# A vision tower on one core: the gates' products with the third expert biases go into four banks, ahead of the first group's third layer and behind the second group's layer one

## Chip, cores and metric

The kernel runs on one core of one Trainium2 chip. The metric is the device time of one execution in microseconds, the median over runs. TensorE is called PE below, VectorE DVE, ScalarE ACT, GpSimd POOL; PSUM has eight banks of 128x512 float32, written here as `ps[:, 0]` to `ps[:, 7]`.

## What is computed

All arithmetic is float32. A 64x64x64x1 input goes through a four-layer Fourier operator, then one attention block with a layer norm, then a mixture of six experts (two chosen per token) and a second layer norm. The change lies in the last part, which the reference writes so:

```
rh = relu(features @ router_w1 + router_b1)
expert_logits = softmax(rh @ router_w2 + router_b2)
top_w, top_i = top_k(expert_logits, 2);  routing_weights = softmax(top_w)
h1 = relu(einsum('bsd,edh->bseh', features, expert_w1) + expert_b1)
h2 = relu(einsum('bseh,ehf->bsef', h1, expert_w2) + expert_b2)
expert_out = einsum('bsef,efo->bseo', h2, expert_w3) + expert_b3
combined = sum over the two chosen of routing_weights * expert_out
h = layernorm(h + combined)
```

The third bias is not added per expert: since the gates are zero for the four experts that are not chosen, `gates @ expert_b3` gives the biases' share of `combined` for a token in one small product, and that share is added to the residual.

## The kernel before

The program is written by hand, engine by engine: each engine has one block of instructions in a fixed order, and all dependencies between engines are semaphore waits (`wait_ge`). Each engine executes its block in order. The four Fourier layers take the time up to about 1027 us, attention and the first layer norm the time up to about 1080 us, and the router and the experts the rest.

The tokens' features lie as `N1` (128 x 2048, tokens on the partitions) and transposed as `N1T`. After the router's logits (L700) the experts are worked through in eight groups n = 0 to 7 of 512 tokens each. For a group PE does:

- layer one (L711): three products of 512 columns, one per pair of experts p, alternating between banks 0 and 1. ACT takes each out with bias and ReLU (L892) into `H1[p]`.
- layer two (L717): three products of 512 columns, banks 2 and 3, taken out by ACT (L895) into `H2[p]`.
- layer three (L736): three sets of four products of 128 columns, in banks 4, 5 and 6, for p = 0, 1, 2. DVE takes them out: for each expert it multiplies the bank by the gate of that expert (L1229, six instructions per group), sums over the experts (L1235), adds the residual (L1236), and makes the layer norm (L1238 to L1243, ACT's square root L908, then `out_3`, L1220 and L1221, two groups later). From there 16 output transfers leave.

The gates themselves are made on DVE and ACT while PE does group 0: DVE's chain L1178 to L1203 with two exponentials of ACT inside (L898, and L901, which ACT does after group 0's layer two). Its end is semaphore `gate`.

Then, in group 1 between layer two and layer three, PE does the bias products: it waits for `gate`, transposes the gates (two transposes, L722, into bank 7), ACT copies them out (L904, `gateT`), and PE multiplies them by `EB3`, the third biases laid out in blocks, in four products of 512 columns (L729). All four go into bank 7, so product k waits (`nb_sb`) until DVE has added product k-1 to `N1` (L1210):

```
for k in range(4):
    if k:
        pe.wait_ge(T["nb_sb"], k)
    mm(ps[:, 7, :], gateT[...k // 2...], EB3[...k % 2...]).then_inc(T["nb_ps"], 1)
```

On DVE these four additions stand behind the gates and ahead of group 0's L1229; so nothing of layer three is taken out before they are done. Layer three of group n waits for `l3_rd` of group n-1 (its banks read), and layer three of group 0 waits for nothing but `H2`. Matrix names in the profile are those of the buffers, which are shared: `fws` holds `N1T`, `N1` and other things, `RT` the gates, `H` the gated products and `H2`, `Z` is `H1`, `so` the layer norm's statistics.

Of the kernel before, what the change touches and what calls it, by code (L numbers as in the profile page):

```python
# [9 lines left out]
ALU = mybir.AluOpType  # L10
# [138 lines left out]
def program(nc, x, fw, w12, pT, small, ew, const, out):  # L149
    with ExitStack() as ctx:  # L150
# [3 lines left out]
        def sem(name):  # L154
            return ctx.enter_context(nc.semaphore(name))

        ps = ctx.enter_context(nc.psum_tensor("ps", [128, 8, 512], F32))
# [3 lines left out]
        def K(name):  # L161
            a, w = AT[name]
            return cs[:, a:a + w]

        def W(name):
            a, w = SAT[name]
            return sm[:, a:a + w]
# [104 lines left out]
        N1, N1T, T0, T1 = [Ff[:, NT * i:NT * i + NT] for i in range(4)]  # L272
# [12 lines left out]
        EB3 = Hf[0:96, 4 * NT:4 * NT + 16 * D]  # L285
        gateT = RT[:].rearrange("p a b c d e -> p (a b c d e)")[0:96, 1152:1408]
        st = sb("st", 4, 32)
        so = sb("so", 4, 8, 4)
        gt = RT[:].rearrange("p a b c d e -> p (a b c d e)")[:, 0:6 * 32 * E].rearrange("p (a b c) -> p a b c", a=6, b=32)
# [12 lines left out]
        T = {n: sem("t_" + n) for n in names}  # L302
# [64 lines left out]
        def _(pe):  # L367
            mm = pe.matmul
# [8 lines left out]
            for l in range(L):  # L377
                a = mm(ps[0:32, 0, 4 * l:4 * l + 4], W("w2n")[0:32, 32 * l:32 * l + 32], W("q1T")[0:32, :], start=True, stop=True)
# [7 lines left out]
            for w, name in enumerate(("Wq", "Wqs", "Wk", "Wks", "Wv")):  # L386
                for i in range(2):
                    a = mm(ps[64 * i:64 * i + 64, 3, 64 * w:64 * w + 64], W("WqcT" if w < 2 else "WkvcT")[0:64, :], W(name)[0:64, :], start=True, stop=True)
# [6 lines left out]
            for j in range(4):  # L395
                for k in range(4):
                    c = 512 * j + 128 * k
                    a = pe.transpose(ps[:, j, 128 * k:128 * k + 128], XN[:, c:c + 128], K("ident"))
                a.then_inc(e_pe, 1)
            for j in range(4):  # L400
                pe.wait_ge((e_act, e_dve)[j % 2], j // 2 + 1)
                a = mm(ps[64 * (j % 2):64 * (j % 2) + 64, 4 + j // 2, :], K("x_col"), XNT[:, 512 * j:512 * j + 512], start=True, stop=True)
                if j % 2:
                    a.then_inc(e_pe, 1)
            for j in range(2):
                pe.wait_ge((e_act, e_dve)[j], 3)
                for k in range(4):
                    a = pe.transpose(ps[:, 6 + j, 128 * k:128 * k + 128], US[:, j, 128 * k:128 * k + 128], K("ident"))
# [4 lines left out]
            for j in range(2):  # L413
                a = mm(ps[0:112, 6, 0:384], K("x_row")[:, 112 * j:112 * j + 112],
                       UX[:, NKY * j:NKY * j + NKY, :].rearrange("p a b -> p (a b)"), start=(j == 0), stop=(j == 1))
# [4 lines left out]
            for k in range(K6):  # L420
                a = pe.transpose(ps[:, 7, 48 * k:48 * k + 48], xs[:, k], K("ident")[0:48, 0:48])
# [132 lines left out]
            for l in range(L - 1):  # L554
# [3 lines left out]
                n = l * BP  # L558
# [7 lines left out]
                with pe.Fori(0, BP - 2) as t:  # L566
                    n = l * BP + t
# [7 lines left out]
                n = l * BP + (BP - 2)  # L575
# [4 lines left out]
                n = l * BP + (BP - 1)  # L580
# [6 lines left out]
            n = l * BP  # L587
# [8 lines left out]
            with pe.Fori(2, BP - 1) as t:  # L596
                n = l * BP + t
# [4 lines left out]
            n = l * BP + BP - 1  # L602
# [64 lines left out]
            for j in range(4):  # L667
                pe.wait_ge(T["qk_mul"], 13 + j)
                for k in range(4):
                    c = 512 * j + 128 * k  # L670
                    a = mm(ps[:, j, 128 * k:128 * k + 128], XTT[:, c:c + 128], wb[:, 4, :], start=True, stop=True)
# [27 lines left out]
            for g in range(16):  # L699
                a = mm(ps[:, 7, 12 * g:12 * g + 12], RHS[0:64, 128 * g:128 * g + 128], wr2[0:64].rearrange("p a b -> p (a b)"), start=True, stop=True)  # L700
            a.then_inc(T["lg_ps"], 1)
            pe.wait_ge(T["t_load"], 16 * 13)

            for n in range(8):
                i, j = n // 4, n % 4
                r = slice(64 * i, 64 * i + 64)
                for p in range(3):
                    m = 3 * n + p
                    if m >= 2:
                        pe.wait_ge(T["l1_sb"], m - 1)  # L710
                    mm(ps[:, m % 2, :], ew1[r, 128 * p:128 * p + 128], N1T[r, 512 * j:512 * j + 512], start=True, stop=True).then_inc(T["l1_ps"], 1)  # L711
                for p in range(3):
                    m = 3 * n + p
                    pe.wait_ge(T["l1_sb"], m + 1)
                    if m >= 2:
                        pe.wait_ge(T["l2_sb"], m - 1)
                    mm(ps[:, 2 + m % 2, :], ew2[:, 128 * p:128 * p + 128], H1[p], start=True, stop=True).then_inc(T["l2_ps"], 1)  # L717
                if n == 1:

                    pe.wait_ge(T["gate"], 1)  # L720
                    for k in range(2):
                        a = pe.transpose(ps[0:96, 7, 128 * k:128 * k + 128], gt[:, 0].rearrange("p a b -> p (a b)")[:, 96 * k:96 * k + 96], K("ident"))  # L722
                    a.then_inc(T["gt_ps"], 1)
                    pe.wait_ge(T["gt_sb"], 1)
                    pe.wait_ge(T["eb3_rdy"], 1)
                    for k in range(4):
                        if k:
                            pe.wait_ge(T["nb_sb"], k)
                        mm(ps[:, 7, :], gateT[:, 128 * (k // 2):128 * (k // 2) + 128], EB3[:, 512 * (k % 2):512 * (k % 2) + 512],  # L729
                           start=True, stop=True).then_inc(T["nb_ps"], 1)  # L730
                for p in range(3):
                    pe.wait_ge(T["l2_sb"], 3 * n + p + 1)
                    if n:
                        pe.wait_ge(T["l3_rd"], 3 * n - 2 + p)
                    for k in range(4):
                        a = mm(ps[:, 4 + p, 128 * k:128 * k + 128], H2[p][:, 128 * k:128 * k + 128], ew3[:, 128 * p:128 * p + 128],  # L736
                               start=True, stop=True)
                    a.then_inc(T["l3_ps"], 1)


        @block.scalar
        def _(act):
# [64 lines left out]
            with act.Fori(0, L - 1) as l:  # L807
# [5 lines left out]
                with act.Fori(0, BP - 2) as t:  # L813
                    n = l * BP + t
# [4 lines left out]
                n = l * BP + (BP - 1)  # L819
# [7 lines left out]
            n = (L - 1) * BP  # L827
            zt_last_copy(n)
            with act.Fori(0, BP // 2 - 1) as t:
                for u in range(2):  # L830
                    n = (L - 1) * BP + 2 * t + u
# [3 lines left out]
            n = (L - 1) * BP + BP - 2  # L835
# [49 lines left out]
                act.wait_ge(T["rh_ps"], j + 1)  # L885
                act.activation(RHS[0:64, 512 * j:512 * j + 512], ps[0:64, 4 + j, :], ACT.Relu, bias=W("rb1")[0:64, :]).then_inc(T["rh_sb"], 1)

            def hidden(n):

                for p in range(3):  # L890
                    act.wait_ge(T["l1_ps"], 3 * n + p + 1)
                    act.activation(H1[p], ps[:, (3 * n + p) % 2, :], ACT.Relu, bias=W("eb1")[:, p:p + 1]).then_inc(T["l1_sb"], 1)  # L892
                for p in range(3):
                    act.wait_ge(T["l2_ps"], 3 * n + p + 1)
                    act.activation(H2[p], ps[:, 2 + (3 * n + p) % 2, :], ACT.Relu, bias=W("eb2")[:, p:p + 1]).then_inc(T["l2_sb"], 1)  # L895

            act.wait_ge(T["lg_sh"], 1)
            act.activation(gt[:, 1], gt[:, 0], ACT.Exp).then_inc(T["lg_exp"], 1)  # L898
            hidden(0)
            act.wait_ge(T["g_dif"], 1)  # L900
            act.activation(gm[:, 3], gm[:, 2], ACT.Exp).then_inc(T["g_exp"], 1)  # L901
            hidden(1)
            act.wait_ge(T["gt_ps"], 1)
            cp(gateT, ps[0:96, 7, 0:256]).then_inc(T["gt_sb"], 1)  # L904
            for n in range(2, 8):
                hidden(n)
                act.wait_ge(T["lo_v"], n - 1)
                act.activation(so[:, 2, n - 2], so[:, 1, n - 2], ACT.Sqrt).then_inc(T["lo_std"], 1)  # L908
            for n in range(6, 8):
# [5 lines left out]
        def _(ve):  # L915
# [9 lines left out]
            tt, ts, cp = ve.tensor_tensor, ve.tensor_scalar, ve.tensor_copy  # L925
# [18 lines left out]
            for xr in range(4):  # L944
                a = ts(S0[:, xr, :], K("gy_row"), comp[:, 2:3], gxp[:, xr:xr + 1], ALU.mult, ALU.add)
# [8 lines left out]
            for j in range(2):  # L954
                ve.wait_ge(e_pe, 7 + j)
                src = ps[:, 6 + j, :].rearrange("p (k h m) -> p k h m", k=4, h=2)
                for h in range(2):
                    a = cp(dst[:, j, h], src[:, :, h, 0:48].rearrange("p k (o m) -> p k o m", o=2))
# [8 lines left out]
            for t in range(BP):  # L967
                a = ts(PSEL[:, 128 * t:128 * t + 128], pb, K("of_pair")[:, t:t + 1], None, ALU.mult)
# [65 lines left out]
            with ve.Fori(0, L - 1) as l:  # L1034
# [10 lines left out]
                with ve.Fori(0, BP - 2) as t:  # L1045
                    n = l * BP + t
# [7 lines left out]
                n = l * BP + (BP - 2)  # L1054
# [6 lines left out]
                n = l * BP + (BP - 1)  # L1061
# [8 lines left out]
            n = l * BP  # L1070
# [4 lines left out]
            with ve.Fori(1, BP // 2) as t:  # L1075
                for u in range(2):
                    n = l * BP + 2 * t + u
# [4 lines left out]
            n = l * BP + BP - 1  # L1082
# [122 lines left out]
            gate = lg.rearrange("p (h i) e -> p h i e", i=2)  # L1205

            for k in range(4):
                c = slice(512 * k, 512 * k + 512)
                ve.wait_ge(T["nb_ps"], k + 1)
                a = tt(N1[:, c], N1[:, c], ps[:, 7, :], ALU.add).then_inc(T["nb_sb"], 1)  # L1210
            n1v = N1.rearrange("p (h i d) -> p h i d", i=2, d=D)
            y1v = Y1.rearrange("p (h i d) -> p h i d", i=2, d=D)
            ov = OUT.rearrange("p (h i d) -> p h i d", i=2, d=D)
# [9 lines left out]
            for n in range(8):  # L1223
                i, j = n // 4, n % 4
                for p in range(3):
                    ve.wait_ge(T["l3_ps"], 3 * n + p + 1)
                    pv = ps[:, 4 + p, :].rearrange("p (h e d) -> p e h d", e=2, d=D)
                    for e in range(2):
                        a = tt(gp[:, 2 * p + e], pv[:, e], gate[:, 4 * j:4 * j + 4, i, 2 * p + e].unsqueeze(2).to_broadcast([128, 4, 64]), ALU.mult)  # L1229
# [210 lines left out]
```

## Time and profile before

| | |
|---|---|
| median of 3 runs | 1189.37 us (1188.35 to 1192.56) |
| profiled execution, its time | 1189.78 us |
| its span, first to last instruction | 1188.0 us |
| PE busy in the span | 1062.7 us (89%) |
| DVE busy | 888.9 us (75%) |
| ACT busy | 594.5 us (50%) |
| mean granted clock of TensorE | 0.951 |

The profile is one execution. Its views are: a page of totals; the chain of work that ended last (followed back from the last instruction, each piece being the work that released the next); the timeline of an engine, in which each row says how long the engine sat idle before it and who ended that; the waits; and windows, which give each engine's busy time and the granted clock of TensorE in a stretch. A granted clock of 1.00 is 2.4 GHz, 0.50 is 1.2 GHz. The span and the time differ by 1.8 us here, which lie around the program's instructions.

### The profile page before, as it was taken

The numbers are of one execution on the slowest core, as the hardware profiler recorded it, in microseconds if no ns is written. First come the engines' busy times: TensorE is split into PE (matmuls) and PEld (weight loads), VectorE is DVE, ScalarE is ACT, GpSimd is POOL, SyncE is SP. The second block draws the span as 40 slices with busy tenths as digits, with TensorE's granted clock in tenths as the row PEclk, the third lists the DMA queues.
The fourth block names the chain that finished last, engine by engine and source line by source line (L and its number), as shares of the span: only waits on it lengthen the run. The fifth ranks groups of instructions, "written<-read, shape, count | busy, mean of one in ns | idle before, by whom it ended". The sixth has DMA issues, their size and how long they took to land.

```text
span 1188.0 us, 87606 instructions
## 1 busy us (share of the span) xinstructions
PE 1062.7 (89%) x40142; PEld 650.9 (55%) x40142; DVE 888.9 (75%) x1354; ACT 594.5 (50%) x1135; POOL 203.2 (17%) x276
## 2 busy tenths in 40 slices
PE   4779999999769999999769999999779999878895
PEld 2555555555455555555445555555456666554353
DVE  3738888888637888888637888888637777594597
ACT  1544555555334555555334555555347778433252
POOL 0000045414000111111000111111013333320000
PEclk9889999999989999999989999999879999996798
DMA  6005600030000300000000300000000000000000
GB/s 239 2 4 67 75 0 0 0 159 0 4 4 1 159 0 0 0 0 0 3 4 1 159 0 0 0 0 0 3 7 4 0 0 0 8 2 0 1 12 25
DMA packets 41736, 27.95 MB, mean 24 GB/s; under 512 B 39752, under 2 KB 40904, under 8 KB 41160
## 3 DMA queue, kind: packets, MB, share of 16 engines
q1 hardware_dynamic: 41672, 26.97, 8.0%
q8 instruction: 55, 0.90, 0.3%
q14 instruction: 9, 0.07, 0.0%
HBM read 25.92 MB, written 1.05 MB: 23 GB/s over the span
## 4 chain that ended last, share of the span: by engine, by line
PE 83%; DVE 6%; issue 4%; ACT 2%; POOL 0%; DVEq 0%; ACTq 0%; POOLq 0%
PE ps L439 12%; PE ps L474 12%; PE ps L455 12%; PE ps L515 11%; PE ps L485 10%; PE ps L502 9%; PE ps L529 4%; PE ps L548 4%; PE ps L711 2%; PE ps L717 2%; PE ps L736 2%; ACT R L777 1%; PE ps L620 1%; DVE RT L992 1%; PE ps L649 1%
## 5 line engine op out<-in xcount | busy, mean ns | idle before, releaser
L777 ACT ACTIVATE R<-ps 128x512 f32<-128x512 f32 x384 | 203.7, 625 | 183.3 <-PE ps L474 183.3
L992 DVE STREAM_TRANSPOSE RT<-R 128x1024 f32<-128x1024 f32 x192 | 237.7, 1239 | 29.2 <-ACT R L777 22.8
L1282 POOL COPY Zs<-Z 128x288 f32 (+1 forms) x128 | 92.1, 719 | 692.5 <-PE ps L439 634.3
L439 PEld LDWEIGHTS ps<-w1c,Zs 64*32 64x32 f32 x12288 | 132.8, 107 | 98.8 <-issue 98.1
L1003 DVE STREAM_TRANSPOSE UT<-ps 128x512 f32<-128x512 f32 x192 | 186.1, 1042 | 0.0
L455 PE MATMUL ps<-cs,Zt 64*64 64x64 f32 x8192 | 156.7, 226 | 9.0 <-issue 5.6
L439 PE MATMUL ps<-w1c,Zs 64*32 64x64 f32 x12288 | 155.1, 229 | 10.5 <-POOL Zs L1282 7.3
L455 PEld LDWEIGHTS ps<-cs,Zt 64*64 64x64 f32 x8192 | 138.9, 139 | 45.6 <-issue 40.7
L474 PE MATMUL ps<-V,cs 25*64 25x512 f32 x2048 | 147.3, 625 | 2.1 <-DVE G L1014 0.7
L515 PE MATMUL ps<-RT,qs 128*32 128x256 f32 x2048 | 137.6, 383 | 7.7 <-DVE RT L992 3.1
L771 ACT COPY V<-ps 128x512 f32<-128x512 f32 x192 | 105.1, 601 | 78.5 <-PE ps L455 78.5
L502 PEld LDWEIGHTS ps<-cs,UT 32*64 32x64 f32 x9216 | 105.9, 131 | 43.7 <-issue 43.6
L485 PE MATMUL ps<-R,cs 64*32 64x512 f32 x1536 | 124.6, 689 | 3.1 <-ACT R L777 3.1
L1020 DVE TENSOR_TENSOR H<-H,ps 128x144 f32 (+1 forms) x192 | 86.3, 502 | 54.0 <-PE ps L529 54.0
L502 PE MATMUL ps<-cs,UT 32*64 32x48 f32 x9216 | 118.0, 228 | 3.7 <-DVE UT L1003 2.3
L474 PEld LDWEIGHTS ps<-V,cs 25*64 25x64 f32 x2048 | 34.1, 132 | 107.4 <-issue 103.9
L515 PEld LDWEIGHTS ps<-RT,qs 128*32 128x32 f32 x2048 | 61.4, 108 | 45.3 <-issue 14.3
L789 ACT COPY X<-ps 128x288 f32<-128x288 f32 x96 | 38.4, 400 | 88.8 <-PE ps L502 88.8
L983 DVE COPY Zt<-ps 128x384 f32<-128x384 f32 x96 | 51.9, 540 | 25.1 <-PE ps L439 25.1
L1008 DVE TENSOR_TENSOR XT<-ps,X 128x288 f32<-128x288 f32 x96 | 44.0, 458 | 35.6 <-ACT X L789 35.3
L1014 DVE TENSOR_TENSOR G<-G,ps 128x256 f32 (+1 forms) x128 | 52.9, 414 | 17.7 <-PE ps L515 17.7
L548 PE MATMUL ps<-H,fws 64*64 64x64 f32 x2304 | 44.2, 233 | 21.4 <-issue 16.8
(181 smaller groups left out, 1050.4 us busy)
## 6 DMA issues: line engine op xcount, KB each, us to landing
fws<-in_fw SPq DMA_DIRECT2D x4, 4608.0 KB, 13.7
fws<-in_x SPq DMA_DIRECT2D x64, 64.0 KB
out<-fws SPq DMA_DIRECT2D x16, 64.0 KB, 2.1
cs<-in_const SPq DMA_DIRECT2D x1, 825.5 KB, 7.4
sm<-in_small SPq DMA_DIRECT2D x1, 435.0 KB, 5.1
fws<-in_ew SPq DMA_DIRECT2D x12, 16.0 KB
R<-in_ew SPq DMA_DIRECT2D x1, 192.0 KB
pbd<-in_pT SPq DMA_DIRECT2D x4, 0.4 KB
```

The costliest lines, as they stand in the source:

```text
L439: a = mm(ps[q:q + 32, 4 + kyp, 64 * k:64 * k + 64], Zs[r, k, b, :], w1c[r, ri].rearrange("p c s -> p (c s)"), start=True, stop=True)
L455: a = mm(ps[64 * h:64 * h + 64, bank + b, 64 * j:64 * j + 64], Zt[r, c:c + 2].rearrange("p g k -> p (g k)"), K("row_inv")[r, :], start=Tru ...
L474: a = mm(ps[64 * j:64 * j + 64, g, :], K("col_inv")[32 * g:32 * g + 25, :], vv[32 * g:32 * g + 25, j], start=True, stop=True)
L485: a = mm(ps[32 * g:32 * g + 32, 6 + j, :].rearrange("p (w g x) -> p w g x", w=16, x=2), K("col_fwd")[r, :], R[r, i, 16 * h:16 * h + 16].re ...
L502: a = mm(ps[64 * h:64 * h + 64, (1, 6, 2, 7)[g], 48 * kg:48 * kg + 48], UT[r, m:m + 2, :].rearrange("p a c -> p (a c)"), K("row_fwd")[r, 4 ...
L515: a = mm(ps[32 * xt:32 * xt + 32, 0, 0:256], qs[:, v].rearrange("p a b -> p (a b)"), RT[:, :, :, xt, v, :], start=(v == 0), stop=(v == 1))
L548: a = mm(ps[q:q + 64, 2 * (d % 2) + o, 64 * s:64 * s + 64], fws[r, NKX * k + kxi].rearrange("p a b -> p (a b)"), H[r, k, kxi].rearrange("p ...
L771: cp(V[:, b, :], ps[:, bank + b, :]).then_inc(v_ready, 1)
L777: act.activation(r_part(g), ps[:, g, :].rearrange("p (w a x) -> p w a x", w=4, x=2), ACT.Relu).then_inc(r_ready, 1)
L992: ve.transpose(RT[:, i].rearrange("p a b c d -> p (a b c d)"), R[:, i].rearrange("p a b c -> p (a b c)")).then_inc(rt_ready, 1)
L1003: ve.transpose(UT[:, :, 16 * j:16 * j + 16].rearrange("p m c -> p c m"), ps[:, 6 + j, :].rearrange("p (c x) -> p c x", x=32)).then_inc(ut_ ...
L1282: po.tensor_copy(Zs[:, :, :, 0:NKX], Z[:, :, :, bass.ds(t, 1), :].rearrange("p k x a i -> p k (a i) x")).then_inc(zs_ready, 1)
```

## The change

On PE, the order of groups 0 and 1 is changed, and the four products go into banks 4 to 7, one each, with no wait between them. On ACT the gates' copy moves ahead of group 1's layer-two activations. On DVE the order stays; the additions read banks 4 to 7. Layer three of group 0 gets a wait for the addition that read its bank.

```diff
+            def experts_3(n):
                 for p in range(3):
                     pe.wait_ge(T["l2_sb"], 3 * n + p + 1)
                     if n:
                         pe.wait_ge(T["l3_rd"], 3 * n - 2 + p)
+                    else:
+                        pe.wait_ge(T["nb_sb"], p + 1)
                     for k in range(4):
...
+            experts_1(0)
+            experts_2(0)
+            experts_1(1)
+
+            pe.wait_ge(T["gate"], 1)
+            for k in range(2):
+                a = pe.transpose(ps[0:96, 7, 128 * k:128 * k + 128], gt[:, 0].rearrange("p a b -> p (a b)")[:, 96 * k:96 * k + 96], K("ident"))
+            a.then_inc(T["gt_ps"], 1)
+            pe.wait_ge(T["gt_sb"], 1)
+            pe.wait_ge(T["eb3_rdy"], 1)
+            for k in range(4):
+                mm(ps[:, 4 + k, :], gateT[:, 128 * (k // 2):128 * (k // 2) + 128], EB3[:, 512 * (k % 2):512 * (k % 2) + 512],
+                   start=True, stop=True).then_inc(T["nb_ps"], 1)
+            experts_3(0)
+            experts_2(1)
+            experts_3(1)
+            for n in range(2, 8):
+                experts_1(n)
+                experts_2(n)
+                experts_3(n)
...
-            hidden(1)
+            hidden_1(1)
             act.wait_ge(T["gt_ps"], 1)
             cp(gateT, ps[0:96, 7, 0:256]).then_inc(T["gt_sb"], 1)
+            hidden_2(1)
...
                 ve.wait_ge(T["nb_ps"], k + 1)
-                a = tt(N1[:, c], N1[:, c], ps[:, 7, :], ALU.add).then_inc(T["nb_sb"], 1)
+                a = tt(N1[:, c], N1[:, c], ps[:, 4 + k, :], ALU.add).then_inc(T["nb_sb"], 1)
```

The order on PE before, from group 0's last layer-two product to the start of group 1's layer three (L736 is layer three, L722 the gates' transposes, L729 the bias products, `H` and `RT` in L729 are `EB3` and `gateT`):

```order
L717 MATMUL ps<-Z,fws 128x512 [waits t_l2_sb,t_l1_sb]
L736 MATMUL ps<-fws,H 128x128 [waits t_l2_sb]
...
L711 MATMUL ps<-fws,R 128x512 [waits t_l1_sb] x3
L717 MATMUL ps<-Z,fws 128x512 [waits t_l2_sb,t_l1_sb] x3
L722 MATMUL ps<-cs,RT 96x128 [waits t_gate]
L722 MATMUL ps<-cs,RT 96x128
L729 MATMUL ps<-H,RT 128x512 [waits t_eb3_rdy,t_gt_sb]
L729 MATMUL ps<-H,RT 128x512 [waits t_nb_sb] x3
L736 MATMUL ps<-fws,H 128x128 [waits t_l3_rd,t_l2_sb]
```

The same place on PE in the changed kernel, whose line numbers differ (L711 is still layer one, L719 is layer two, L739 the transposes, L744 the bias products, L729 is now layer three):

```order
L719 MATMUL ps<-Z,fws 128x512 [waits t_l2_sb,t_l1_sb]
L711 MATMUL ps<-fws,R 128x512 [waits t_l1_sb] x3
L739 MATMUL ps<-cs,RT 96x128 [waits t_gate]
L739 MATMUL ps<-cs,RT 96x128
L744 MATMUL ps<-H,RT 128x512 [waits t_eb3_rdy,t_gt_sb]
L744 MATMUL ps<-H,RT 128x512 x3
L729 MATMUL ps<-fws,H 128x128 [waits t_nb_sb,t_l2_sb]
...
L719 MATMUL ps<-Z,fws 128x512 [waits t_l2_sb,t_l1_sb] x3
L729 MATMUL ps<-fws,H 128x128 [waits t_l3_rd,t_l2_sb]
```

The transposes and the products have moved ahead of group 0's layer three and group 1's layer two, and three waits for `nb_sb` have gone from the products to group 0's layer three. On ACT the gates' copy (L904 before, L921 in the changed kernel) stood here before, behind group 1's layer two (L895):

```order
L901 ACTIVATE gm<-gm 128x32 [waits t_g_dif]
L892 ACTIVATE Z<-ps,sm 128x512 [waits t_l1_ps] x3
L895 ACTIVATE H<-ps,sm 128x512 [waits t_l2_ps] x3
L904 COPY RT<-ps 96x256 [waits t_gt_ps]
L892 ACTIVATE Z<-ps,sm 128x512 [waits t_l1_ps] x3
```

and stands there now (L918 is the exponential, L906 layer one, L911 layer two):

```order
L918 ACTIVATE gm<-gm 128x32 [waits t_g_dif]
L906 ACTIVATE Z<-ps,sm 128x512 [waits t_l1_ps] x3
L921 COPY RT<-ps 96x256 [waits t_gt_ps]
L911 ACTIVATE H<-ps,sm 128x512 [waits t_l2_ps] x3
L906 ACTIVATE Z<-ps,sm 128x512 [waits t_l1_ps] x3
```

The copy has moved ahead of three activations; nothing else on ACT has changed its place.

## Rows read from the trace of the kernel before

**Rows 1.** The page: busy us, share of the span, instructions of an engine.
```profile
PE 1062.7 (89%) x40142; PEld 650.9 (55%) x40142; DVE 888.9 (75%) x1354; ACT 594.5 (50%) x1135; POOL 203.2 (17%) x276
```

**Rows 2.** The chain that ended last, pieces in time: start, us, what.
```profile
1097.14 2.68 PE ps L736 x24
1099.82 2.95 PE ps L711 x6
1102.77 1.91 PE ps L717 x4
...
1104.70 1.11 PE ps L717 x2
...
1106.83 1.14 PE ps L729 x2
...
1117.84 5.46 PE ps L736 x24
1123.30 3.08 PE ps L711 x6
...
1172.66 2.69 PE ps L736 x24
```

**Rows 3.** Timeline of PE, bias products: start, us, what, idle before and releaser.
```profile
1109.17 1.43 PE L729 MATMUL ps<-H,RT 96*128 96x512 f32 x2 [1.22 <-DVE fws L1210]
1111.37 2.08 PE L729 MATMUL ps<-H,RT 96*128 96x512 f32 x2 [0.78 <-DVE fws L1210]
1114.22 2.07 PE L729 MATMUL ps<-H,RT 96*128 96x512 f32 x2 [0.78 <-DVE fws L1210]
1117.84 2.48 PE L736 MATMUL ps<-fws,H 128*128 128x128 f32 x10 [1.54 <-DVE H L1229]
```

**Rows 4.** Timeline of ACT, group 1.
```profile
1100.91 0.69 ACT L892 ACTIVATE Z<-ps,sm 128x512 f32<-128x512 f32 x1 [2.92 <-PE ps L711]
1101.77 0.69 ACT L892 ACTIVATE Z<-ps,sm 128x512 f32<-128x512 f32 x1 [0.17 <-PE ps L711]
...
1105.83 0.69 ACT L895 ACTIVATE H<-ps,sm 128x512 f32<-128x512 f32 x1 [0.42 <-PE ps L717]
1106.42 0.36 ACT L904 COPY RT<-ps 96x256 f32<-96x256 f32 x1
```

**Rows 5.** Timeline of DVE: end of the gates, additions, layer-three reads.
```profile
1099.63 0.36 DVE L1203 TENSOR_TENSOR RT<-RT 128x192 f32<-128x192 f32 x1
1108.43 0.69 DVE L1210 TENSOR_TENSOR fws<-fws,ps 128x512 f32<-128x512 f32 x1 [8.43 <-PE ps L729]
...
1116.94 2.08 DVE L1229 TENSOR_TENSOR H<-ps,RT 128x256 f32<-128x256 f32 x6
1119.05 2.78 DVE L1235 TENSOR_REDUCE H<-H 128x256 f32<-128x1536 f32 x1
...
1124.43 2.07 DVE L1229 TENSOR_TENSOR H<-ps,RT 128x256 f32<-128x256 f32 x6
...
1131.96 2.07 DVE L1229 TENSOR_TENSOR H<-ps,RT 128x256 f32<-128x256 f32 x6
...
1140.02 2.07 DVE L1229 TENSOR_TENSOR H<-ps,RT 128x256 f32<-128x256 f32 x6
...
1173.59 2.54 DVE L1229 TENSOR_TENSOR H<-ps,RT 128x256 f32<-128x256 f32 x6
```

**Rows 6.** Windows: length, busy PE, PEld, DVE, ACT, POOL (instructions), clock, DMA.
```profile
1054.00:1058.00 4.00, 1.22 (x13) 0.86 (x10) 3.83 (x8) 2.96 (x7) 0.00 (x0) 1.00 0.00 0
...
1086.00:1096.00 10.00, 10.00 (x17) 4.27 (x17) 6.24 (x18) 3.11 (x5) 0.00 (x0) 0.50 0.00 0
...
1106.00:1110.00 4.00, 1.97 (x5) 0.60 (x4) 0.69 (x1) 0.78 (x2) 0.00 (x0) 0.98 0.01 2
...
1110.00:1123.00 13.00, 9.90 (x29) 6.19 (x28) 7.87 (x14) 0.00 (x0) 0.00 (x0) 0.50 0.01 1
...
1140.00:1175.00 35.00, 34.96 (x150) 19.49 (x149) 33.01 (x69) 16.98 (x29) 0.00 (x0) 1.00 0.06 16
```

More of the change, by code:

```diff
@@ L702, in _, with experts_1 @@
             pe.wait_ge(T["t_load"], 16 * 13)
-            for n in range(8):
+            def experts_1(n):
                 i, j = n // 4, n % 4
@@ L711, in _, with experts_2 @@
                     mm(ps[:, m % 2, :], ew1[r, 128 * p:128 * p + 128], N1T[r, 512 * j:512 * j + 512], start=True, stop=True).then_inc(T["l1_ps"], 1)
+            def experts_2(n):
                 for p in range(3):
@@ L717, in _ @@
                     mm(ps[:, 2 + m % 2, :], ew2[:, 128 * p:128 * p + 128], H1[p], start=True, stop=True).then_inc(T["l2_ps"], 1)
[L718 to L730, printed above, removed]
+            def experts_3(n):
                 for p in range(3):
@@ L886, in _, with hidden_1 @@
                 act.activation(RHS[0:64, 512 * j:512 * j + 512], ps[0:64, 4 + j, :], ACT.Relu, bias=W("rb1")[0:64, :]).then_inc(T["rh_sb"], 1)
-            def hidden(n):
+            def hidden_1(n):
                 for p in range(3):
@@ L892, in hidden, with hidden_2 @@
                     act.activation(H1[p], ps[:, (3 * n + p) % 2, :], ACT.Relu, bias=W("eb1")[:, p:p + 1]).then_inc(T["l1_sb"], 1)
+            def hidden_2(n):
                 for p in range(3):
@@ L898, in _ @@
             act.activation(gt[:, 1], gt[:, 0], ACT.Exp).then_inc(T["lg_exp"], 1)
-            hidden(0)
+            hidden_1(0)
+            hidden_2(0)
             act.wait_ge(T["g_dif"], 1)
             act.activation(gm[:, 3], gm[:, 2], ACT.Exp).then_inc(T["g_exp"], 1)
-            hidden(1)
+            hidden_1(1)
             act.wait_ge(T["gt_ps"], 1)
             cp(gateT, ps[0:96, 7, 0:256]).then_inc(T["gt_sb"], 1)
+            hidden_2(1)
             for n in range(2, 8):
-                hidden(n)
+                hidden_1(n)
+                hidden_2(n)
                 act.wait_ge(T["lo_v"], n - 1)
```

## The prediction

> **What bounds the kernel now.** I read the page first. PE is busy 89% of the span and DVE 75% [rows 1]; that is a mean over stages, so it says only that PE is the one to look at. The change touches nothing before about 1097 us, so the next view is the chain that ended last, from there on. Its pieces are PE's, one behind the other, with one hole: from the end of the first bias product (1106.83 + 1.14 = 1107.97) to 1117.84, where group 1's layer three starts [rows 2]. In that hole PE and DVE take turns. PE's timeline shows it: before products 1, 2 and 3 PE sat idle 1.22, 0.78 and 0.78 us, each time released by DVE's addition L1210, and 1.54 us before layer three, released by DVE's L1229 [rows 3]. DVE for its part sat idle 8.43 us before the first addition [rows 5]. So here neither engine is the bound; the single bank is.
>
> Behind the hole PE is the bound: between 1140 and 1175 it is busy 34.96 of 35 us, DVE 33.01 [rows 6], and the chain is PE's to the end of group 7's layer three (1172.66 + 2.69 = 1175.35) [rows 2]. What remains after it is DVE's last group and the last transfer, and it follows at a fixed distance. So a microsecond that PE gains before group 2 is a microsecond of the kernel's time, as long as DVE keeps up.
>
> The windows show a second price of the hole. The granted clock is 0.98 in 1106:1110, during which PE was busy 1.97 of 4 us, and 0.50 (1.2 GHz) over all of 1110:1123 [rows 6]. Products 2 and 3 took 2.08 and 2.07 us instead of the 1.14 of the first [rows 2, 3], and group 1's layer three 5.46 instead of group 0's 2.68 [rows 2]. The half clock thus costs (2.07 - 1.14) + (2.08 - 1.14) + about 0.3 in product 1 (1.43) + 2.78 = 4.9 us; the turns themselves make the rest.
>
> **The change, step by step.** Everything up to 1097.14, the end of group 0's layer two, is the same in both orders. I lay the new order from there, with before's durations at full clock.
>
> 1. Group 1's layer one: 2.95 us [rows 2], ends 1100.09. Its inputs are long there, and ACT keeps its usual distance.
> 2. Gates. `gate` is complete at 1099.63 + 0.36 = 1099.99 [rows 5], 0.1 us ahead of PE's need. The wait costs nothing in this trace, but by 0.1 us only; behind it in PE's queue now stand group 0's layer three and all that follows. DVE's chain and ACT's exponential inside it stand at unchanged places, so that time holds.
> 3. Transposes and copy. Before, PE's last layer-two product ended at 1105.81 (1104.70 + 1.11), ACT's last activation started 1105.83, the copy 1106.42 for 0.36, and the first product started 1106.83 [rows 2, 4]: 1.02 us from one to the other, set by ACT, with the transposes under the activation. The new place looks the same, with a layer-one activation in front of the copy: the first product starts at 1100.09 + 1.02 = 1101.11. If the transposes don't fit under the activation it is some tenths more; I take 0 and keep 0.5 for the range.
> 4. Four products into four banks. The first takes 1.14 [rows 2]; a 512-column product behind another one at full clock comes 0.86 later (ACT is released at 1100.91 and 1101.77 by two of layer one) [rows 4]. 1.14 + 3 x 0.86 = 3.72, so they end at 1104.83. DVE adds each beside the next product: 0.69 us against 0.86 [rows 5]. No row shows such an addition beside a product into another bank. The bounds are 0, and each of three additions stalling PE in full, 3 x 0.69 = 2.1 us; I take 0, since DVE's reads of layer three take the same 2.07 us per six when PE works on other banks [rows 5].
> 5. Group 0's layer three, now waiting for the additions: the first is over at about 1103.4 even with the 0.41 us that DVE took before its first one (1107.97 + 0.41 gives 1108.4 [rows 2, 5]), the third by 1104.9, while banks 4 and 6 are wanted at 1104.8 and 1106.6. So no wait: 2.68 us, ends 1107.51. It is not extra work: the 2.68 at 1097.14 has moved here.
> 6. Group 1's layer two, 3.02 (1.91 + 1.11), ends 1110.53; its layer three, 2.68 at full clock, ends 1113.21 [rows 2].
>
> At that point before stood at 1123.30, the start of group 2's layer one [rows 2]. PE is 10.1 us earlier, 4.9 of them from the clock and 5.2 from the turns.
>
> **Does DVE keep up?** The last read of a group ends 0.77 us behind PE (1173.59 + 2.54 = 1176.13 against 1175.36) [rows 2, 5]. So group 0's sum L1235 starts at about 1108.3 instead of 1119.05. From there to group 1's reads are 5.38 us (1124.43 - 1119.05), to group 2's 7.53, and to each further one 8.06 (1140.02 - 1131.96) [rows 5]: 1108.3 + 5.4 + 7.5 + 5 x 8.06 = 1161.5 for group 7's reads. PE lets them start at 1173.59 - 10.1 = 1163.5. DVE has 2 us in hand, so PE's gain arrives whole. ACT has more room still (16.98 of 35 us) [rows 6].
>
> Sum: the profiled execution's time of 1189.78 less 10.1 is 1179.7. The median of the runs lies 0.4 below that execution, which gives 1179.3; I say 1179.5.
>
> **What the clock may do** is the largest unknown. In the new order PE has one idle of about 0.8 us (from the transposes' end to 1101.11) where it had five. Stretches with much more idle kept the full clock: in 1054:1058 PE was busy 1.22 of 4 us at 1.00 [rows 6]. Against this stands that 1106:1110 with 1.97 busy was followed by the fall. The new stretch 1099 to 1103 would have 3.2 busy of 4, so I take no fall.
>
> The Trainium skill (TensorE: Matmul & The Clock Gate, section "A second HAM failure mode: psum-queue depth-cycling") speaks against a kernel whose PE cycles through PSUM banks with short idles between groups of matmuls: the clock then goes back and forth between its two levels. This trace agrees for the old order, with 0.50 in 1110:1123 behind idles of 0.8 to 1.2 us; for the new one the rule would let the fall come again behind the one idle that is left, which is the first rival. The Trainium skill (the same page, section "Part 4: PE-mode transpose") adds that transposes don't count as busy for the clock; no row here shows them apart.
>
> **Rivals.**
>
> - *The clock falls in the new order too*, behind the wait for the gates' copy. For it: the half clock that came after 1106:1110, and one more spell of 10 us (1086:1096) in which PE was busy throughout [rows 6], so a spell outlasts its cause. Against: the single idle. Price: in the new order PE is dense, so a spell of 10 to 13.6 us costs half of itself, 5.0 to 6.8. The gain is 3.3 to 5.1: 1184.3 to 1186.1, say 1185. Chance 0.13. The same size comes out if, in most runs of the old kernel, the clock doesn't fall where it did in the profiled one; then the gain is the turns' 5.2.
> - *DVE or PE is held by something unseen*: the additions stall the products (2.1), the transposes stick out (0.5), DVE loses more than its 2 us. The gain is 7.5 to 8.5: 1181 to 1182. Chance 0.10; a mild form of the forecast.
> - *The gates' wait takes the place of the turns, and the kernel is slower.* The wait for `gate` on PE now has group 0's layer three and group 1's layer two behind it as well, and DVE waits for both. PE arrives at 1100.09 and the gate comes at 1099.99; each microsecond by which it came later would cost one. It is a loss of over 0.5% only if the gate comes after 1100.1 + 10.1 + 6 = 1116. DVE's chain is fully laid out in the trace and none of its parts moves, so nothing supplies 16 us: 1196 if it did. Chance 0.02.
> - *No change*: DVE is the real bound from group 1 on and PE only waits differently. Against it the 2 us in hand; DVE's pace of 8.06 would have to be above PE's of 2.95 + 1.91 + 1.11 + 2.68 = 8.65 us a group [rows 2, 5]. 1189. Chance 0.03.
>
> **How the numbers follow.** Forecast, 1178 to 1181: 0.72; rivals 0.13, 0.10, 0.02, 0.03. The predicted time is the forecast's, 1179.5. The range has to leave out no more than 0.2: forecast and the second rival hold 0.82, and I take in the lower edge of the first, since the clock is the term I know least, so 1177.5 to 1184.5. The bound for faster is 0.5%, or 5.95 us, about what a measurement of this kernel can tell from no change: below 1183.4. Forecast and second rival lie there, with a part of the first: 0.86. Within 0.5%: 0.12. Slower: 0.02.
>
> **What the changed profile would show.** Right: four products 0.86 apart with no idle between them; one idle of PE of 0.7 to 1.1 us before the first, released by ACT's copy; additions 0.7 to 0.9 apart; granted clock 1.00 from 1097 to the end of group 7's layer three; group 1's layer three in 2.7 us; group 2's layer one starting near 1113.2; PE's chain unbroken to about 1165.3, and DVE's reads of groups 1 to 3 back to back. Wrong: a window of 0.50 after 1100 (first rival), PE idle with DVE's L1229 as releaser in later groups (DVE bound), or idle with the gates' last operation as releaser (third).

## The result and the profile after

The changed kernel took 1177.72 us in the median of 4 runs (1175.07 to 1177.91), the kernel before 1188.86 in 4 runs (1187.83 to 1192.56): a ratio of 0.9901, 95% interval 0.9876 to 0.9926. The gain is 11.1 us by the two medians and 11.8 us by the ratio, where 10.1 were forecast. The median lies just inside the range of 1177.5 to 1184.5, but the ratio puts the changed kernel at about 1177.1 (0.9901 x 1188.86), 0.4 us below it. Timed again with 6 runs against 27 runs of before, the ratio was 0.9918 (0.9896 to 0.9939), 9.7 us.

The profiled execution took 1175.07 us (span 1173.2). Line numbers have moved: L719 is layer two, L739 the transposes, L744 the bias products, L729 on PE layer three; on DVE L1229 is the addition, L1248 the layer-three reads, L1254 the sum. The chain that ended last, from the end of group 0's layer two, answers to [rows 2]:

```profile
1092.87 2.97 PE ps L711 x6
1095.86 0.69 ACT Z L906
1096.54 0.26 ACT RT L921
...
1096.85 3.70 PE ps L744 x8
1100.55 2.68 PE ps L729 x24
1103.23 1.72 PE ps L719 x4
1104.96 1.10 PE ps L719 x2
1106.06 2.68 PE ps L729 x24
1108.74 2.95 PE ps L711 x6
```

The hole of [rows 2, 3] is gone. What is left of it are ACT's two operations between PE's pieces, an activation and the gates' copy. PE's timeline gives the idle in it, 0.66 us, released by the copy:

```profile
1095.77 0.42 PE L739 MATMUL ps<-cs,RT 128*96 128x128 f32 x2
1096.85 3.70 PE L744 MATMUL ps<-H,RT 96*128 96x512 f32 x8 [0.66 <-ACT RT L921]
```

This is DVE's timeline, to be read against [rows 5]. The four additions run beside the products: the first three one behind the other (1.97 us), the fourth after an idle of 0.17 us that the last product ended. Group 0's sum starts 5.6 us after the first addition (1098.45 to 1104.06), where before it was 10.6 us (1108.43 to 1119.05). From group 5 on the reads take 2.54 us:

```profile
1095.35 0.36 DVE L1222 TENSOR_TENSOR RT<-RT 128x192 f32<-128x192 f32 x1
1098.45 1.97 DVE L1229 TENSOR_TENSOR fws<-fws,ps 128x512 f32<-128x512 f32 x3 [2.74 <-PE ps L744]
1100.59 0.69 DVE L1229 TENSOR_TENSOR fws<-fws,ps 128x512 f32<-128x512 f32 x1 [0.17 <-PE ps L744]
1101.48 2.54 DVE L1248 TENSOR_TENSOR H<-ps,RT 128x256 f32<-128x256 f32 x6 [0.20 <-PE ps L729]
1104.06 2.82 DVE L1254 TENSOR_REDUCE H<-H 128x256 f32<-128x1536 f32 x1
...
1133.13 2.35 DVE L1248 TENSOR_TENSOR H<-ps,RT 128x256 f32<-128x256 f32 x6
...
1141.60 2.54 DVE L1248 TENSOR_TENSOR H<-ps,RT 128x256 f32<-128x256 f32 x6
```

The windows (columns as in [rows 6]) show the clock at 1.00 and PE busy 60.92 of 61 us from the products to the start of group 7's layer three at 1157.81; in 1158:1161, where that ends, the clock is 1.00 too. The second row is the wait for the gates' copy, with PE busy 3.34 of 4 us:

```profile
1097.00:1158.00 61.00, 60.92 (x256) 34.05 (x257) 56.12 (x109) 27.98 (x44) 0.00 (x0) 1.00 0.04 9
...
1093.00:1097.00 4.00, 3.34 (x9) 1.08 (x9) 1.80 (x6) 3.02 (x6) 0.00 (x0) 1.00 0.00 0
```

The stretch that the change touches runs from PE's end of group 0's layer two to its start of group 2's layer one. On PE's timeline it was 1096.98 to 1123.23 before, 26.25 us, and is 1092.80 to 1108.67 now, 15.87: 10.4 us. But this execution is 14.7 us shorter than the profiled one of before. The other 4.3 us lie ahead of the changed stretch, where both kernels have the same instructions on PE: group 0's layer one starts at 1082.36 instead of 1087.06, which is 4.7 us, and group 0 itself gives 0.5 of them back. A part of the 4.7 can be seen in the windows: in 65:80, where layer 0 begins, the clock was at its upper level here and partly at 1.2 GHz before. After:

```profile
65.00:80.00 15.00, 8.83 (x434) 6.26 (x434) 3.07 (x7) 5.72 (x12) 2.03 (x3) 1.00 0.02 4
```

Before:

```profile
65.00:80.00 15.00, 11.19 (x433) 7.66 (x422) 3.87 (x7) 6.30 (x12) 2.02 (x3) 0.77 0.02 4
```

### The profile page after: what moved, and what is told of

Same layout as the page of the kernel before. It is cut to its first block, busy times and chain, and to the rows that moved or that the text cites. A ratio compares the mean times of both kernels' runs of the same rounds, so it can differ in the third digit from the quotient of the medians.

```text
span 1173.2 us, 87609 instructions
## 1 busy us (share of the span) xinstructions
PE 1054.4 (90%) x40142; PEld 648.5 (55%) x40142; DVE 889.8 (76%) x1354; ACT 594.3 (51%) x1135; POOL 202.9 (17%) x276
## 4 chain that ended last, share of the span: by engine, by line
PE 83%; DVE 5%; issue 4%; ACT 2%; POOL 0%; DVEq 0%; ACTq 0%; POOLq 0%
PE ps L474 12%; PE ps L439 12%; PE ps L455 12%; PE ps L515 11%; PE ps L485 10%; PE ps L502 9%; PE ps L529 4%; PE ps L548 4%; PE ps L711 2%; PE ps L719 2%; PE ps L729 2%; ACT R L791 1%; PE ps L620 1%; DVE RT L1011 1%; PE ps L649 1%
## 5 line engine op out<-in xcount | busy, mean ns | idle before, releaser
L548 PE MATMUL ps<-H,fws 64*64 64x64 f32 x2304 | 45.0, 238 | 20.3 <-issue 15.7
```

The source lines that it names most:

```text
L548: a = mm(ps[q:q + 64, 2 * (d % 2) + o, 64 * s:64 * s + 64], fws[r, NKX * k + kxi].rearrange("p a b -> p (a b)"), H[r, k, kxi].rearrange("p ...
```

## The experiments

The table holds seven further measurements; the kernel before was profiled once more as well. It gives each one's time and ratio with its interval, beside two numbers from its trace: the stretch defined above, and the tail from the start of PE's last layer three to the end of the span, which grows when DVE lags. "Gain" is what stretch and tail together are below before's 26.25 + 15.50. Between the two, PE takes 49.14 or 49.15 us in every version and 49.27 in the first profile of before, because the half clock lasted into group 2 there; these 0.13 us are not in the column.

| kernel | median us (runs) | ratio to before | stretch | tail | gain in the trace |
|---|---|---|---|---|---|
| whole change, again | 1177.06 (6) | 0.9918 (0.9896 to 0.9939) | 15.87 | 15.48 | 10.4 |
| new order, one bank | 1183.65 (12) | 0.9978 (0.9960 to 0.9997) | 22.31 | 15.44 | 4.0 |
| old order, four banks | 1179.55 (10) | 0.9944 (0.9926 to 0.9961) | 17.93 | 16.45 | 7.4 |
| before, holes filled | 1183.49 (12) | 0.9980 (0.9964 to 0.9997) | 21.51 | 16.43 | 3.8 |
| change, gates 3.1 us late | 1183.01 (12) | 0.9971 (0.9956 to 0.9986) | 21.69 | 15.48 | 4.6 |
| change, gates earlier | 1176.54 (6) | 0.9908 (0.9889 to 0.9927) | 15.13 | 15.48 | 11.1 |
| the same, idles before the router filled | 1175.89 (6) | 0.9900 (0.9877 to 0.9923) | 15.13 | 15.42 | 11.2 |

The kernel before, in the runs beside the first four, had a median of 1186.28 (27 runs, 1180.86 to 1191.13), beside the others 1186.49 (17 runs, 1181.98 to 1190.42). No interval in the table reaches 1, so each version is faster than before, though those of the second and fourth row end at 0.9997. Stretch and tail come from one execution each.

### The whole change again

> The whole change once more, timed more closely. My theory: the change is worth 10.1 us on the executions' own scale (5.2 from the turns between TensorE and VectorE, 4.9 from the half clock), and the 1 to 2 us beyond it that the first measurement showed are differences in the clock in the four layers ahead of the change. Then the ratio comes to 0.9915 (10.1 of 1189) or within 0.001 of it, the stretch from the end of group 0's layer two to the start of group 2's layer one takes 15.9 us as in the first profile (before: 26.2), and the start of group 0's layer one differs from execution to execution by some microseconds. Rival: the change itself is worth 11.5 to 12; then the ratio is 0.990 again, and the stretch behind group 2 must be shorter too, which the first profile doesn't show.

The ratio was 0.9918, and the stretch took 15.87 us, to the hundredth that of the first profile. Group 0's layer one started at 1087.68 in this execution, 5.3 us later than in the first profile of the same program, and the execution took 1180.39. The trace of the changed stretch is the same, so the difference is ahead of it. The rival, a change worth 11.5 to 12, would need a shorter stretch or tail; neither is there. The timing alone doesn't exclude it: its ratio of 0.990 lies in the interval.

### The order without the banks

```diff
             for k in range(4):
-                mm(ps[:, 4 + k, :], gateT...
+                if k:
+                    pe.wait_ge(T["nb_sb"], k)
+                mm(ps[:, 7, :], gateT...
```

(and the addition reads `ps[:, 7, :]`).

> The new order of groups 0 and 1, but all four products in bank 7 with the three waits for the addition between them, as before. Theory A (the banks are the change): three turns of about 0.75 us of idle and the fall of the clock come back. By the rows of before, products and turns take 2.34 + 1.9 + 1.9 + 1.14 = 7.3 us at full clock against 3.7, so 3.6 us slower than the whole change, and with the clock at half from the second or third product on some 5 more; 1181 to 1186, and a window of 0.50 behind the products. Theory B (the order is the change): within 1 us of the whole change, 1177 to 1179.

Theory A holds: 6.4 us more than the whole change in the trace (22.31 against 15.87). The turns are back with the idles of [rows 3], and the clock falls at the third product (PE's timeline):

```profile
1099.37 1.13 PE L746 MATMUL ps<-H,RT 96*128 96x512 f32 x2 [0.66 <-ACT RT L923]
1101.70 1.13 PE L746 MATMUL ps<-H,RT 96*128 96x512 f32 x2 [1.21 <-DVE fws L1231]
1103.61 1.62 PE L746 MATMUL ps<-H,RT 96*128 96x512 f32 x2 [0.78 <-DVE fws L1231]
1106.01 2.07 PE L746 MATMUL ps<-H,RT 96*128 96x512 f32 x2 [0.78 <-DVE fws L1231]
1107.88 4.31 PE L729 MATMUL ps<-fws,H 128*128 128x128 f32 x24
```

The turns account for the 3.6 us expected. The clock accounts for the other 2.8: the third and fourth product and layer three take 0.5, 0.9 and 1.5 us more than at full clock. That is less than before's 4.9, because here the clock rose again within group 0's layer three (4.31 us for it, between 2.84 and 5.46).

### The banks without the order

```diff
                     for k in range(4):
-                        if k:
-                            pe.wait_ge(T["nb_sb"], k)
-                        mm(ps[:, 7, :], gateT...
+                        if k == 3:
+                            pe.wait_ge(T["l2_sb"], 5)
+                        mm(ps[:, (7, 0, 1, 2)[k], :], gateT...
```

(and the addition reads the same banks).

> The old order of the work, but the four products in four banks that are free there (7, 0, 1 and 2), with no wait between them. Theory A (the banks): products end at about 1110.6 on the old trace's scale, group 1's layer three starts at 1111.8 at full clock instead of 1117.8, ends 8.9 us earlier; but VectorE's first group is then only 5.6 us earlier than before (1113.4 against 1119.05), 5 us behind the new order, and with 2 us in hand it becomes the bound by about 2: 7.0 us faster than before in all, 3.1 slower than the whole change. So about 1182. Theory B (the order): no faster than before by more than 2 us, 1187.

The median was 1179.55, and the trace shows 3.0 us more than for the whole change (17.93 + 16.45 against 15.87 + 15.48), where 3.1 were expected. (The 1182 expected was reckoned from the level of 1189; by ratio the gain was 6.6 us.) The banks alone bring 7.4 of the 10.4 us. PE starts group 1's layer three only when DVE has done four additions and the first reads of group 0:

```profile
1110.36 2.92 PE L736 MATMUL ps<-fws,H 128*128 128x128 f32 x24 [1.54 <-DVE H L1229]
```

DVE's first sum starts 5 us later than in the new order, counted from the end of group 0's layer two, and DVE does not catch up with PE. Its timeline:

```profile
1109.47 2.07 DVE L1229 TENSOR_TENSOR H<-ps,RT 128x256 f32<-128x256 f32 x6
...
1148.75 2.07 DVE L1229 TENSOR_TENSOR H<-ps,RT 128x256 f32<-128x256 f32 x6
...
1164.88 2.07 DVE L1229 TENSOR_TENSOR H<-ps,RT 128x256 f32<-128x256 f32 x6
```

Reads that wait for PE take 2.54 us, as in [rows 5] at 1173.59; here they are 2.07 to the last group, 8.06 apart: DVE is the bound of the kernel's end, though PE itself never waits for it behind group 1. In the changed kernel they take 2.35 in group 4 and 2.54 from group 5 on (above), so PE is the bound from there on, as the prediction had it. One thing more: PE sat idle 0.81 and 1.54 us here, and the clock stayed at 1.00 all through 1097:1165.

### The clock without the turns

```diff
+                    def fill(c):
+                        mm(ps[:, 0, 0:c], ew1[0:64, 0:128], N1T[0:64, 0:c], start=True, stop=True)
+                    fill(256)
                     pe.wait_ge(T["gt_sb"], 1)
...
                            start=True, stop=True).then_inc(T["nb_ps"], 1)
+                        fill(512 if k == 3 else 384)
```

> The kernel before, with one bank and its turns, and added work that nobody reads: layer-one products into bank 0 behind the transposes (256 columns), behind the first three bias products (384 columns each) and behind the last (512 columns), so that TensorE works where it sat idle. If the half clock of 1110 to 1123 costs 4.9 us and the idles cause it, this is 4 to 5 us faster than before, about 1184.5, with the granted clock at 1.00 through the products and group 1's layer three, and those at 2.7 instead of 5.5 us. If the clock falls whatever TensorE does there, or costs nothing, it is the same as before or up to 1 us slower.

Added work made the kernel faster: the ratio was 0.9980. The turns are all still there (DVE's additions start 1.9 us apart), but the clock stays up, so each product takes 1.12 us and group 1's layer three 2.92. The window and the products on PE's timeline:

```profile
1103.00:1118.00 15.00, 13.95 (x50) 6.46 (x49) 8.45 (x14) 1.78 (x4) 0.00 (x0) 1.00 0.00 1
```

```profile
1108.41 1.12 PE L732 MATMUL ps<-H,RT 96*128 96x512 f32 x2
...
1110.32 1.12 PE L732 MATMUL ps<-H,RT 96*128 96x512 f32 x2
...
1112.98 2.92 PE L740 MATMUL ps<-fws,H 128*128 128x128 f32 x24 [0.48 <-DVE H L1233]
```

The stretch is 4.74 us shorter, against the 4.9 of the prediction's working; 0.9 of it is lost again in the tail, since DVE now becomes the bound (its reads take 2.07 us, 8.06 apart, to the last group). That leaves 3.8 us in the trace, and 2.4 by the timing (0.4 to 4.3), short of the 4 to 5 expected. With the idles filled, the fall was gone: in this stretch they were what brought the clock down.

### The gates later

```diff
+            for _ in range(8):
+                then(tt(tmp, tmp, rank, ALU.mult))
             tt(lg, sel1, sel2, ALU.add).then_inc(T["gate"], 1)
```

> The whole change, with eight more operations of VectorE (0.39 us each, on a scratch tile) in the gates' chain behind ACT's exponential, so that the gates come 3.1 us later. My third rival priced this at a microsecond per microsecond once the 0.1 to 0.3 us in hand are used up: TensorE's first bias product 2.9 to 3.1 us later, and so is the end, 3 us slower than the whole change, about 1180, if the clock stays up. TensorE then idles about 3.8 us in one piece; if my first rival's mechanism exists, the clock falls behind it and 3 to 5 us come on top, 1183 to 1185. If the wait were hidden by something, 1177 as the whole change.

This is the first rival and the third made to happen. PE idles 3.08 us for the gates, and the clock falls behind it (0.55 in 1098:1105); the four products take 6.36 us instead of 3.70 (PE's timeline):

```profile
1091.69 3.02 PE L711 MATMUL ps<-fws,R 64*128 64x512 f32 x6
1097.79 0.66 PE L739 MATMUL ps<-cs,RT 128*96 128x128 f32 x2 [3.08 <-DVE RT L1224]
1098.91 6.36 PE L744 MATMUL ps<-H,RT 96*128 96x512 f32 x8 [0.46 <-ACT RT L921]
1105.11 2.84 PE L729 MATMUL ps<-fws,H 128*128 128x128 f32 x24
```

3.1 us on DVE cost 5.8 in the trace: the wait itself, and 2.7 us of half clock in the products. The median of 1183.01 is in the 1183 to 1185 expected for that case. The third rival had priced only the wait, at one microsecond for one. The clock's share is one fall and not a rate, so from this one point it can't be said what a longer wait would cost.

### The gates earlier

On ACT the second exponential goes between `hidden_1(0)` and `hidden_2(0)`; the transposes and ACT's copy go behind the first of group 1's three layer-one products:

```diff
-            hidden_2(0)
             act.wait_ge(T["g_dif"], 1)
             act.activation(gm[:, 3], gm[:, 2], ACT.Exp).then_inc(T["g_exp"], 1)
-            hidden_1(1)
-            act.wait_ge(T["gt_ps"], 1)
-            cp(gateT, ps[0:96, 7, 0:256]).then_inc(T["gt_sb"], 1)
+            hidden_2(0)
+            hidden_1(1, gates_copy)
...
-            experts_1(1)
+            experts_1(1, gates_turn)
```

> The whole change, with ACT's second exponential ahead of group 0's layer-two activations (its input is ready at about the same time as they are), and the gates' transposes and copy behind the first of group 1's three layer-one products, so that the copy is done while TensorE works on the other two. What is left of the hole is gone: 1.08 us from the end of group 1's layer one to the first bias product (1095.77 to 1096.85 in the first profile, 0.42 of it the transposes) shrinks to nothing, with 0.3 for the transposes elsewhere: 0.7 to 0.8 us faster than the whole change, 1176. Rival: the exponential holds ACT up ahead of layer two, or VectorE is the bound by now and the 0.8 us don't arrive; then the same as the whole change.

The stretch is 15.13, 0.74 shorter, as expected, and PE's chain has no other engine in it:

```profile
1095.81 1.05 PE ps L711 x2
1096.86 0.35 PE ps L738 x2
1097.22 1.91 PE ps L711 x4
1099.13 3.63 PE ps L748 x8
1102.76 1.34 PE ps L731 x12
```

The timing (0.9908 against 0.9918) agrees but can't tell 0.7 us from none.

### Filling the idles before the router

```diff
             values(3)
+            def fill(times, bank):
+                for _ in range(times):
+                    mm(ps[:, bank, :], wb[:, 0, :], XTT[:, 0:512], start=True, stop=True)
+            fill(6, 3)
             turn(0, 0, N1, T["n1_sb"], T["nt_ps"])
             for j in range(4):
+                if j == 0:
+                    fill(3, 3)
...
+            fill(1, 0)
             pe.wait_ge(T["rh_sb"], 4)
```

> The same, and added work that nobody reads where TensorE idles before the router: six products of 512 columns into bank 3 ahead of the first turn of the normed features, three ahead of the second, one into bank 0 ahead of the router's logits. If idles bring the clock down, the spell of about 10 to 14 us at 1065 to 1080 that all profiles so far have is gone or shorter; of it some 3 us are on the chain (turns and router products at half clock), so 2 to 4 us faster than the kernel without it, 1173. The spell at 1083 to 1093 may stay, since no filling is done among the logits' 12-column products. If the fall there has another cause, no change or up to 0.5 us slower.

The clock followed: in the kernel without filling it was 0.67 over 1055:1075, with it 1.00. Then it fell all the same among the products of the router's logits, which have 12 columns each, while PE shows as busy, and stayed at 0.50 with PE busy 10.00 of 10 us. The window without filling:

```profile
1055.00:1075.00 20.00, 12.13 (x148) 8.85 (x149) 17.13 (x36) 7.33 (x15) 0.00 (x0) 0.67 0.00 1
```

The windows with filling:

```profile
1055.00:1075.00 20.00, 18.07 (x120) 8.49 (x116) 14.23 (x31) 9.49 (x18) 0.00 (x0) 1.00 0.00 1
1075.00:1080.00 5.00, 4.94 (x32) 4.79 (x32) 0.00 (x0) 1.44 (x2) 0.00 (x0) 0.73 0.00 0
1080.00:1090.00 10.00, 10.00 (x13) 3.77 (x14) 8.04 (x24) 3.80 (x7) 0.00 (x0) 0.50 0.00 0
```

In time it gave 0.9900 against 0.9908, which is within what was measured for either: the expected 2 to 4 us did not show. The traces show some of it. From attention's first product (L649) to the end of group 0's layer two, PE took 64.9 us with filling (1026.09 to 1091.01) and 66.8 without (1028.91 to 1095.74); in the two profiles of the whole change it took 65.9. Whether the filling also delayed some of the turns is not shown.

### Before, once more

> The kernel before, unchanged, profiled once more. Theory: at which moments the clock changes differs from execution to execution by itself. Then group 0's layer one starts some microseconds from the 1087.1 of the first profile (1082 to 1088 in the profiles so far), with other times at half clock ahead of it, and the stretch from the end of group 0's layer two to the start of group 2's layer one differs from 26.2 us by up to 2. Rival: each kernel has its own fixed pattern; then both numbers repeat within 0.3 us.

The execution took 1187.36 us. Group 0's layer one started at 1085.16, 1.9 us from the first profile's, as the theory had it. The stretch was 26.44 us (1094.51 to 1120.95), within 0.2 of the first, which is what the rival had said of it, but not by the same pattern: here the clock was down one product earlier and up again sooner (PE's timeline):

```profile
1104.36 1.13 PE L729 MATMUL ps<-H,RT 96*128 96x512 f32 x2 [0.81 <-ACT RT L904]
1106.70 2.00 PE L729 MATMUL ps<-H,RT 96*128 96x512 f32 x2 [1.22 <-DVE fws L1210]
1109.48 2.08 PE L729 MATMUL ps<-H,RT 96*128 96x512 f32 x2 [0.78 <-DVE fws L1210]
1112.34 2.08 PE L729 MATMUL ps<-H,RT 96*128 96x512 f32 x2 [0.78 <-DVE fws L1210]
1115.95 5.07 PE L736 MATMUL ps<-fws,H 128*128 128x128 f32 x24 [1.53 <-DVE H L1229]
```

Across the eight profiles whose instructions ahead of the experts' groups are those of before, group 0's layer one began at 1081.85, 1082.36, 1083.80, 1085.10, 1085.16, 1085.87, 1087.06 and 1087.68: a spread of 5.8 us with nothing changed ahead of them. Almost all of it is there where attention's first product (L649) starts, at 1026.22 to 1032.25: from it to group 0's layer one PE takes 55.3 to 55.6 us in seven of the eight, and 56.3 in the kernel with filled holes. So the scatter arises in the four Fourier layers.

## Why the prediction was right in its steps and wrong in its number

**The mechanism.** One bank's turns, and the half clock behind them: right, and the two are now shown apart. Filling the holes kept the turns and took the fall away (4.74 us for the clock in the stretch, and 0.13 in group 2, against 4.9 worked out); the late gates brought a fall without any turns.

**Steps 1 to 6.** Their sum for the stretch was 16.07 us (1113.21 - 1097.14); it measured 15.87 in both profiles. Term by term, with the measured value in brackets: layer one 2.95 (2.97); hand-over to the first product 1.02 (1096.85 - 1095.84 = 1.01 on the chain); four products 3.72 (3.70); layers three, two and three 8.38 (8.19 on the chain, 1100.55 to 1108.74). Layer two is the one that was shorter, 2.83 instead of 3.02; its inputs were ready long before, but that this is the reason is not shown. Of the bounds "0 to 2.1 us" for additions beside products in other banks, 0 is the measured one. Against before's row of 26.25, the gain is 10.4 where 10.1 was the forecast.

**DVE keeping up.** Right: 2 us in hand were forecast, and its reads turn from 2.07 to 2.54 us by group 5, which is the time of reads that wait for PE. The old order with four banks shows what would have come without them: DVE 1 us behind at the end.

**The clock in the new order.** No fall, as taken, in either profile behind the one idle of 0.66 us. The first rival is real, though: 3.1 us more of waiting brings it (the gates later). The sentence in the prediction that each microsecond of lateness would cost one is refuted by that run: 3.1 us cost 5.8. The prediction's other case, that the old kernel mostly runs without the fall, is not borne out: the fall is in both profiles of before.

**What failed** is the last step of the sum, that of turning a gain into a time and a range. The prediction says "The change touches nothing before about 1097 us" and takes the 10.1 us of the changed stretch for the whole difference between the two kernels. It put the part ahead of the change at nothing. The instructions there are the same, but their time is not: one and the same instruction at its end starts anywhere within 5.8 us. The 14.7 us between the two profiled executions hold 4.3 us from there. The range had no term for this. It reached only 2 us below the point, built from the change's own unknowns, with the clock counted on the slow side alone. The base was set in the same way: 1189.37, the median of three runs, was taken as the kernel's level, while 27 and 17 further runs have medians of 1186.3 and 1186.5 and scatter from 1180.9 to 1191.1. So the first measurement's 11.8 us was partly a high draw of before. The better one is 9.7, and 10.1 and 10.4 lie inside its interval of 7.2 to 12.3.

That the first measurement came out just below the edge, and not just above it, was chance: its interval for the ratio, 0.9876 to 0.9926, holds the forecast's own ratio of 0.9917 (1179.5 of 1189.37). A better level alone would not have been enough either: from 1186.4, a gain of 10.1 gives 1176.3, and the changed kernel had medians of 1177.7 and 1177.1. What the forecast needed was a range wide enough for the scatter.

**What stays open.** Where the scatter ahead of the change comes from is read from traces only, and the clock is not all of it. Between the profiled executions of before and after it can be most: by windows of 10 us, before had about 82 us at half clock ahead of 1080 and after about 73, which can be worth up to 4.4 of the 4.7 us. Between the two executions of the changed kernel, 5.3 us apart, the same sum gives 79 against 73, up to 2.7 us. The rest is there early: the fourth batch of the products of L548, well ahead of everything that differs, starts at 64.41 in one and 66.93 in the other, though the mean granted clock in 0:66 is the same in both (0.95). Of these 2.5 us, 0.7 are the first input's later arrival and 0.9 are longer pauses between the batches, for which the profile names no cause. The timed gains in the first six rows of the table are also 0.2 to 1.4 us below those of the traces, and that of the last row is 0.7 above. All traced gains lie within the timed intervals, and whether before's profiles drew a dearer spell than its average can't be told from two.

## What to carry to other kernels

A chain of matmuls that share one PSUM bank with a reader on another engine costs the turn each time. Here it cost the clock as well, and the second was as large as the first; moving the products to four banks brought 7.4 of 10.4 us before the order was touched. An order change is worth what the later bound leaves: the rest came because VectorE could start its groups 5 us sooner. Before setting a range, take the level and its scatter from as many runs as there are, and don't treat the median of three as fixed. Give the parts that the change doesn't touch a term of their own in the range.

## What was not expected of the hardware

- Added matmuls that nobody reads made a kernel faster (0.9980, interval to 0.9997), by keeping the granted clock at 1.00 through 1103:1118.
- In the kernel before, the clock fell with no idle over 1.22 us on PE; PE had been busy 1.97 of the 4 us ahead of it [rows 6]. In the old order with four banks it did not fall behind idles of 0.81 and 1.54 us. And in the kernel with the idles before the router filled it fell in a stretch where PE shows as busy 4.94 of 5 us, among products of 12 columns.
- Once down, the clock stayed at 0.50 over 10 us in which PE was busy throughout (1086:1096 before [rows 6], 1080:1090 with filling).
- Idle and fall compound: 3.1 us of waiting cost 5.8.
- Four additions of VectorE beside products into other banks cost TensorE nothing: the products took 3.70 us for four, where 3.72 had been worked out without any cost.
